# A selective-scan mixer with the causal convolution moved from VectorE to TensorE

## What was changed

The convolution is done by TensorE: sixteen matrices of 128 x 128 hold the tap weights on their diagonals, and four of them, applied to the input shifted by 0 to 3 positions, sum a block's convolution in PSUM. ScalarE copies the projection into `conv` behind three positions kept from the chunk before, and later evacuates the sums with the bias. The scan works in place: GpSimd writes db into a slot of one ring of six buffers, and VectorE scans over it (before: four db buffers and three h buffers). TensorE's order of products and the order of their evacuations are rewritten; a third transposed tile of a state now comes behind the step's MID products. Some of ScalarE's small work and the moments of the next input change their step.

```diff
-        MID = [["uT0", "uT1"], [], ["yT0", "yT1", "yT2", "yT3"], ["out0"],
-               ["out1"], ["out2"], ["out3"], [],
-               ["dti0"], ["dti1"], ["dt0"], ["dt2"],
-               ["xhT0", "xhT1"], ["rt0", "z2"], ["z3"], ["xnT0", "xnT1"]]
-        END = [[], [], ["xi0"], ["xi1"],
-               ["xi2"], ["xi3"], ["z0"], ["bc"],
-               [], ["ct"], ["dt1"], ["dt3"],
-               ["z1"], ["rt1"], [], []]
+        MID = [["uT0", "uT1"], [], ["yT0", "yT1"], ["cv0"],
+               ["cv1"], ["cv2"], ["cv3"], [],
+               ["dti1"], ["dt0"], ["dt2"], ["z0"],
+               ["xhT0", "xhT1"], ["z2"], ["rt1"], ["xnT0", "xnT1"]]
+        END = [["xi0"], ["xi1", "xi2"], ["yT2", "yT3"], ["out0", "xi3"],
+               ["out1"], ["out2"], ["out3"], ["dti0"],
+               ["bc"], ["ct", "dt1"], ["dt3"], ["z1"],
+               [], ["rt0"], ["z3"], []]
...
+            tap_diag = sb1("tap_diag", [P, TAPS, IB, P])
-            db = [sb1(f"db{k}", [P, IB, TC]) for k in range(NDB)]
-            h = [sb1(f"h{k}", [P, IB, TC]) for k in range(3)]
+            h = [sb1(f"h{k}", [P, IB, TC]) for k in range(NH)]     # NH = 6
...
-                        wait(pool, scan_done, scans(q, s - NDB))
-                        pool.tensor_tensor(db[ahead_ring(q, s)][:], du[par][:],
+                        if q * NS + s >= NH:
+                            earlier, state = divmod(q * NS + s - NH, NS)
+                            pool.wait_ge(ht_ready, added(earlier, state, tiles_added(state) - 1))
+                            pool.wait_ge(sum_done, q * NS + (s - NH + 1))
+                        pool.tensor_tensor(h[ring(q, s)][:], du[par][:],
...
-                    def keep_spill(q, nxt):
...
+                    def keep_tail(a, nxt):
+
+                        evacuated(act, a - 1, "xi2")
+                        evacuated(act, a - 1, "xi3")
+                        act.wait_ge(halo_loaded, a + 1)
+                        act.activation(spill[nxt][:], conv[:, :, TC:], ACT.Copy).then_inc(tail_kept, 1)
...
-                        if kind == "xi":
-                            act.activation(conv[:, k, 0:TC], bank[:], ACT.Identity,
-                                           scale=vecs[:, (TAPS - 1) * IB + k:(TAPS - 1) * IB + k + 1],
-                                           bias=vecs[:, CONVB + k:CONVB + k + 1]).then_inc(conv_begun, 1)
-                            return
+                            "xi": (conv[:, k, SPILL:], bank[:], ACT.Copy, {}),
+                            "cv": (u[:, k, :], bank[:], ACT.Identity, {"bias": vecs[:, CONVB + k:CONVB + k + 1]}),
...
+                                "cv": (bank[:], lambda j: tap_diag[:, j, k, :], lambda j: conv[:, k, j:j + TC], TAPS),
...
+                    for j in range(TAPS):
+                        for i in range(IB):
+                            dve.tensor_scalar(tap_diag[:, j, i, :], ident[:], vecs[:, j * IB + i:j * IB + i + 1], None,
+                                              ALU.mult).then_inc(diag_ready, 1)
...
-                        def tap(tile, j):
...
-                            done = dve.scalar_tensor_tensor(out=conv[:, tile, begin:begin + TC], in0=bank[:],
-                                                            scalar=vecs[:, j * IB + tile:j * IB + tile + 1],
-                                                            in1=conv[:, tile, begin:begin + TC],
-                                                            op0=ALU.mult, op1=ALU.add)
...
-                                if ahead and s == 12 and i == 0:
+                                if ahead and s == 7 and i == 1:
                                     moments_in()
-                                if pre and 3 <= s < 7 and i > 0:
-                                    tap(s - 3, i - 1)
```

More of the change, by code:

```diff
@@ L115, in mixer_moe @@
         xn_ready = sem("xn_ready")
-        conv_begun = sem("conv_begun")
-        taps_added = sem("taps_added")
-        spilled = sem("spilled")
+        diag_ready = sem("diag_ready")
+        halo_loaded = sem("halo_loaded")
+        tail_kept = sem("tail_kept")
         u_ready = sem("u_ready")
@@ L192, in mixer_moe @@
-        EVAC_M = [["yT0", "yT1"] if s == 2 else ["xhT0"] if s == 12 else ["rt0"] if s == 13 else [] for s in range(NS)]
+        MID = [["uT0", "uT1"], [], ["yT0", "yT1"], ["cv0"],
[6 more added lines that the diff above has]
+               [], ["rt0"], ["z3"], []]
@@ new lines, in mixer_moe @@
+        EVAC_A = [[], ["uT1", "xi0"], ["xi2"], ["yT2", "yT3"],
+                  ["out0", "xi3"], ["out1"], ["out2"], ["out3"],
+                  ["dti0"], ["bc"], ["ct", "dt1"], ["dt3"],
+                  ["z1"], ["xhT0"], ["z2", "rt0"], ["rt1", "z3"]]
+        EVAC_M = [["yT0"] if s == 2 else ["xhT1"] if s == 13 else [] for s in range(NS)]
+        EVAC_B = [["uT0"], ["xi1"], ["yT1"], ["cv0"],
+                  ["cv1"], ["cv2"], ["cv3"], [],
+                  ["dti1"], ["dt0"], ["dt2"], ["z0"],
+                  [], [], [], ["xnT0", "xnT1"]]
@@ L193, in mixer_moe @@
+        BANK = dict(uT0=0, uT1=1, xi0=0, xi1=1, xi2=0, yT0=1, yT1=0, yT2=1, yT3=0, cv0=1, out0=0, xi3=1,
+                    cv1=0, out1=1, cv2=0, out2=1, cv3=0, out3=1, dti0=0, dti1=1, bc=0, dt0=1, ct=0, dt1=1,
+                    dt2=0, dt3=1, z0=0, z1=1, xhT0=0, xhT1=1, z2=0, rt0=1, rt1=0, z3=1, xnT0=0, xnT1=1)
         ORDER = [name for s in range(NS) for name in MID[s] + END[s]]
@@ L241, in evacuated @@
             eng.wait_ge(mm_free[bank], earlier + 1)
+        NH = 6
         def ring(q, s):
[L245 to L251, removed]
+            return (q * NS + s) % NH
         def scans(q, s, i=IB - 1):
@@ L402, in _ @@
                                        base=0, pattern=[[-1, P]], channel_multiplier=1).then_inc(ident_ready, 1)
-                    pool.memset(conv[:, :, TC:], 0.0).then_inc(carry_zeroed, 1)
                     for k in range(2):
@@ L406, in _ @@
                     pool.memset(carry[:], 0.0).then_inc(carry_zeroed, 1)
-                    pool.wait_ge(carry_zeroed, 4)
+                    pool.wait_ge(carry_zeroed, 3)
                     pool.wait_ge(a_ready, 1)
@@ L425, in chunk @@
                                 c_times_h(q, s - 2)
-                            if pre and s == 7:
-                                keep_spill(q, nxt)
                             if post and s == 9:
@@ L433, in chunk @@
                                 newton(nt_mid, mv_mid, guess_mid, p * 2 + 2, norm_mid, p * 7 + 1)
-                            if ahead and s == 13:
+                            if ahead and s == 10:
                                 pool.wait_ge(aggr_in, c * TT + TT)
@@ L444, in chunk @@
                                                    ).then_inc(dt_ready, 1)
-                            if ahead and s == 14:
+                            if ahead and s == 12:
                                 newton(nt_in, mv_in, guess_in, c * 2 + 2, norm_in, c * 7 + 1)
@@ L523, in _ @@
                     act.wait_ge(a_ready, 2)
+                    act.wait_ge(carry_zeroed, 3)
                     def chunk(q):
@@ L549, in chunk @@
                                 if pre:
-                                    act.wait_ge(spilled, (a + 1) * 3)
-                                    act.activation(u[:], conv[:, :, 0:TC], ACT.Silu).then_inc(u_ready, 1)
+                                    evacuated(act, q, "cv0")
+                                    evacuated(act, q, "cv3")
+                                    act.activation(u[:], u[:], ACT.Silu).then_inc(u_ready, 1)
                                 if units:
-                                    evacuated(act, q - 1, "z0")
+                                    evacuated(act, q - 1, "z2")
                                     evacuated(act, q - 1, "z3")
@@ L562, in chunk @@
                                                ).then_inc(guess_mid, 1)
[L563 to L574, removed]
+                            if pre and s == 5:
+                                keep_tail(a, nxt)
+                            if ahead and s == 11:
                                 act.wait_ge(norm_in, c * 7 + 1)
@@ L579, in chunk @@
                                 act.activation(nt_in[:, 2, :], nt_in[:, 1, :], ACT.Exp, scale=-0.5).then_inc(guess_in, 1)
+                            if pre and s == 12:
+                                softplus_exp(q, a, 0)
+                            if pre and s == 13:
+                                softplus_log(a, 1)
+                            if units:
+                                decay(q, par, s, 2)
+                            for name in wanted(EVAC_M[s], q):
+                                evacuate(q, name)
+                            if post and s == 10:
+                                normalise_mid(q, p, (0, 1))
+                            if post and s == 11:
+                                normalise_mid(q, p, (2, 3))
+                            if pre and s == 12:
```

(76 more changed lines are left out.)

## The program it belongs to

```python
# mixer, on layernorm(x): x is 2 x 2048 x 256, D_INNER 512, D_STATE 16, D_CONV 4
xz = inputs @ W_in
x, z = jnp.split(xz, 2, axis=-1)
x = lax.conv_general_dilated(x, conv_w, window_strides=(1,), padding=[(D_CONV - 1, 0)],
        dimension_numbers=('NWC', 'WIO', 'NWC'), feature_group_count=D_INNER) + conv_b
x = jax.nn.silu(x)
dt_in, Bm, Cm = jnp.split(x @ W_x, [D_MODEL, D_MODEL + D_STATE], axis=-1)
dt = jax.nn.softplus(dt_in @ W_dt + b_dt)
# per state s: h = exp(dt * A) * h_before + dt * B * x ; y = sum over s of C * h, + x
y = _selective_scan(x, dt, -jnp.exp(A_log), Bm, Cm, D) * jax.nn.silu(z)
x = residual + y @ W_out
# then an RMS norm, a router, and 16 experts of 256 tokens each (fc1, gelu, fc2), all in float32
```

## The kernel as it stood

| | before |
|---|---|
| median of 3 runs | 1340.11 us (1339.73 to 1340.16) |
| the profiled execution | 1340.03 us, span 1338.3 us |
| VectorE (DVE) busy | 1158.6 us, 87% |
| GpSimd (POOL) busy | 1048.4 us, 78% |
| TensorE (PE) busy | 970.0 us, 72% |
| ScalarE (ACT) busy | 779.4 us, 58% |
| scans on VectorE | 512 of 1270 ns |
| db products on GpSimd | 128 of 4532 ns |

### One profiled run, no edit

One profiled execution on the slowest core, in us unless ns is written; L12 is line 12 of the kernel. 1 busy time (PEld: TensorE's weight loads), 2 busy tenths in 40 slices (PEclk: granted clock), 3 DMA queues, 4 the chain that ended last, 5 costly groups with the idle time before them and its releaser, 6 DMA issues. The chain is left out here.

```text
span 1338.3 us, 15727 instructions
## 1 busy us (share of the span) xinstructions
PE 970.0 (72%) x5193; PEld 675.1 (50%) x5193; DVE 1158.6 (87%) x1518; ACT 779.4 (58%) x1372; POOL 1048.4 (78%) x580
## 2 busy tenths in 40 slices
PE   4856868776876777687758777776756525899996
PEld 1333446445543644464445446444644413689995
DVE  3088899999999999999999999999999188799995
ACT  3545655685577567556855775675564210588884
POOL 1398799889898988997898989899996000578884
PEclk9978978997999799889979997998867756999998
DMA  3111212221122212122221221132121060477762
GB/s 116 49 60 48 61 53 74 72 84 64 59 66 80 75 48 90 56 75 67 90 64 60 65 79 58 47 91 69 59 75 49 32 251 0 157 234 242 244 180 33
DMA packets 72901, 116.30 MB, mean 87 GB/s; under 512 B 11722, under 2 KB 50292, under 8 KB 68596
## 3 DMA queue, kind: packets, MB, share of 16 engines
q1 hardware_dynamic: 65396, 106.38, 24.2%
q0 software_dynamic: 7168, 8.66, 3.5%
q10 hardware_dynamic: 256, 0.26, 0.1%
HBM read 101.64 MB, written 13.37 MB: 86 GB/s over the span
## 5 line engine op out<-in xcount | busy, mean ns | idle before, releaser
L893 DVE TENSOR_TENSOR_SCAN h<-dx,carry,db 128x512 f32<-128x512 f32 x512 | 637.3, 1270 | 82.1 <-POOL db L461 43.0
L461 POOL TENSOR_TENSOR db<-du,bb 128x2048 f32<-128x2048 f32 x128 | 580.0, 4532 | 1.6
L633 ACT ACTIVATE dx<-dt,a_sb 128x512 f32<-128x512 f32 x512 | 346.7, 688 | 272.2 <-DVE h L893 271.6
L724 PE MATMUL hT<-ident,h 128*128 128x128 f32 x1280 | 222.5, 314 | 249.1 <-DVE h L893 140.6
L724 PEld LDWEIGHTS hT<-ident,h 128*128 128x128 f32 x1280 | 161.4, 158 | 339.0 <-DVE h L893 192.9
L471 POOL TENSOR_TENSOR h<-h,cc 128x1024 f32<-128x1024 f32 (+1 forms) x128 | 232.6, 1817 | 25.5 <-ACT carry L627 25.4
L850 DVE SCALAR_TENSOR_TENSOR y<-hT,c_tok,y 128x512 f32<-128x512 f32 x296 | 214.5, 727 | 0.0
L742 PE MATMUL acc<-ident,h 128*128 128x128 f32 x768 | 121.1, 301 | 3.3 <-POOL h L471 3.3
L742 PEld LDWEIGHTS acc<-ident,h 128*128 128x128 f32 x768 | 105.3, 159 | 31.0 <-issue 23.3
L817 PE MATMUL mm<-u,w_x_sb 128*128 128x512 f32 (+1 forms) x192 | 99.6, 670 | 15.8 <-ACT u L551 15.8
L1390 POOL DMA_INDIRECT xe<-xhat_dram,idx_all x32 | 41.9, 1311 | 84.2 <-POOLq L1076 69.8
(11 more groups left out here) (203 smaller groups left out, 1573.9 us busy)
## 6 DMA issues: line engine op xcount, KB each, us to landing
bb<-b_scratch SPq DMA_DIRECT2D x128, 256.0 KB, 3.4
raw<-in_L_ffn_fc_weight_dram SPq DMA_DIRECT2D x32, 1024.0 KB, 6.3
cc<-b_scratch SPq DMA_DIRECT2D x128, 128.0 KB, 2.9
x_in<-in_L_attn_inputs_dram SPq DMA_DIRECT2D x8, 512.0 KB, 4.7
x_res<-in_L_attn_inputs_dram SPq DMA_DIRECT2D x8, 512.0 KB, 4.8
out_dram<-x_res SPq DMA_DIRECT2D x8, 512.0 KB, 4.0
xhat_dram<-xhat SPq DMA_DIRECT2D x8, 512.0 KB, 4.0
b_all<-in_L_ffn_fc_bias_dram SPq DMA_DIRECT2D x1, 2048.0 KB, 20.6
```

Of the source, the lines that this page charges most:

```text
L461: pool.tensor_tensor(db[ahead_ring(q, s)][:], du[par][:], bb[s % NBB][:].unsqueeze(1).broadcast_to([P, IB, TC]), ALU.mult).then_inc(db_rea ...
L633: act.activation(dx[i % 2][:], dt[par][:, i, :], ACT.Exp, scale=a_sb[:, i, s:s + 1]).then_inc(da_ready, 1)
L724: last = pe.transpose(hT[(n - 1) % 2][:, i * P:(i + 1) * P], h[ring(q, s)][:, i, t * P:(t + 1) * P], ident[:])
L893: dve.tensor_tensor_scan(h[ring(q, s)][:, i, :], dx[i % 2][:], db[ahead_ring(q, s)][:, i, :], carry[:, par, s, i:i + 1], ALU.mult, ALU.add ...
```

## Measured

The edit hardly moved the run time (+0.22%).

| | before | after |
|---|---|---|
| median of 12 runs | 1340.01 us (1338.35 to 1341.57) | 1342.88 us (1341.26 to 1344.18) |
| ratio, 95% interval | | 1.0022 (1.0013 to 1.0031) |
| span of the profiled execution | 1338.3 us | 1342.4 us |
| VectorE (DVE) busy | 1158.6 us | 1098.5 us |
| TensorE (PE) busy | 970.0 us | 1050.2 us |

The kernel became slightly slower, by 0.2%. VectorE lost 60 us of work, and the time did not follow.

What follows compares the result with a forecast made beforehand. VectorE (112.7 us) and GpSimd (110.1 us) were taken to limit a 120.6 us chunk in turns. A chunk falling to about 114 us saves 46 us over seven, the opening about zero: 1294 us, range 1280 to 1318.

Steps and rivals of the forecast that it cites:

- 46 us saved in the steady part: Over seven chunks: each goes from 120.6 to about 114 us, 6.6 us less, 46 us in all.
- VectorE's taps bound the steady part and made GpSimd wait: Steady chunk: VectorE busy 112.7 of 120.6 us; GpSimd waits about 5.4 us per chunk for the last tap.
- GpSimd's 110 us is the floor of a chunk: Steady chunk: GpSimd keeps its 110 us and becomes the floor, so at most 10.6 us per chunk can be gained.
- Four tap products cost TensorE about 8 us a chunk and fit into their steps: Tap steps: four matmuls per product take 1.98 us; moving input products out makes them fit, with steps 0 to 3 tight.
- TensorE goes from 91.4 to about 99 us busy per chunk: Steady chunk: the four added tap products bring TensorE's busy time from 91.4 to about 99 us.
- 3 to 5 us a chunk for late transposes and decays: Steady chunk: an allowance of 3 to 5 us for transposes and decays that come late.
- Asking for the next input's moments earlier: Steady chunk: moments asked for five steps earlier; GpSimd had waited 10.8 us in total for them; no separate gain given.
- The opening is even: Opening: loses serial ScalarE and VectorE turns, pays for sixteen small diagonal builds; net about zero.
- The strongest way to the other side: Steps 0 to 6: TensorE falls behind, each of seven chunks grows by 2.5 us, giving 1358 us; slower given 0.09.

## Looking back

### Why the prediction was wrong

It forecast 1294 us from 46 us saved in the steady part and nothing lost in the opening. Measured were 18.1 us saved and 21.6 us lost, and 1342.88 us in all, 0.2% slower than before. So of the 49 us between forecast and measurement 28 us lie in the steady part and 21.6 us in the opening.

The main cause of both is the time of the tap products on TensorE, which was put at little more than half its size and, in the opening, at nothing. With three of the four tap matmuls of each block left out of the changed kernel, and nothing else touched, it took 1289.99 us: the first scan could begin 12.4 us earlier, and the seven chunks that compute a next convolution were 40.6 us shorter.

What turned the sign is the opening, the work ahead of the first scan. There the length of the serial chain counts, for no scan runs beside it. The convolution of the first chunk went from two engines that worked beside the projections to tap products that TensorE runs in one line with them: from the first projection to the end of the SiLU it took 31.0 us in place of 16.8 us. With only this convolution put back on ScalarE and VectorE, the changed kernel took 1328.75 us, 0.8% faster than the kernel before (ratio 0.9916, 0.9899 to 0.9932). The rest of the opening's loss is read from the traces and was not tested alone: sixteen builds of diagonal matrices on VectorE, 3.2 us in all, stand ahead of the first moments and delay them by 2.9 us, and 4.4 us more pass between the SiLU and GpSimd's first product for the scan. In the new order ScalarE evacuates all of dt's products and two z products before it begins the first softplus there, at 77.3 us; before, it began the softplus between dt's evacuations.

Step by step:

- VectorE's taps bound the steady part and made GpSimd wait. Right: with two of the three taps per block left out of the kernel before, a chunk fell from 122.2 to 117.8 us and the kernel to 1307.14 us.
- GpSimd's 110 us is the floor of a chunk. Right in kind (it is 112 us from db to db), but the changed kernel did not come near it, with 120.2 us. With one tap matmul per block in place of four it did: 111.9 us busy of a chunk of 113.6 us.
- Four tap products cost TensorE about 8 us a chunk and fit into their steps. This step failed. They took 4 x 3.60 = 14.4 us in the trace, 13.7 us counted to the start of the next instruction. The row behind it was a projection shown as "x4, 1.98 us", which I read as four matmuls; it has two, and the trace lists each float32 matmul twice. The source said so: a projection loops over two slices of the contraction, a tap product over four taps. By this size a tap step needs 7.34 us of TensorE alone (it ran with no idle time at a granted clock of 1.00), against 8.00 us of the VectorE-bound step before, and the first of the four, which also holds an input projection, 9.7 us. That is above the 6.8 us of GpSimd's step, so TensorE became the limit there: it needed 31.7 us for four steps of GpSimd's that take 27.2 us. With one tap matmul per block in place of four the six steady chunks took 114.1 us each: 10 to 11 us of TensorE work cost 6.1 us of each chunk.
- TensorE goes from 91.4 to about 99 us busy per chunk. Near, but by luck: over six chunks its mean went from 91.9 to 100.4 us. The products added 13.7 us or more, and the other matmuls took less. Part of that is the granted clock, 0.92 to 0.95 in these chunks against 0.89 to 0.93 before; the rest is open. A mean of 100 us in a chunk of 120 us also hid four steps in which TensorE had no time left.
- 3 to 5 us a chunk for late transposes and decays. The mechanism was right and the size too low. VectorE waits 24.7 us for transposes over the steady part, where that group of instructions waited for nothing before, and 40.3 us for decays (30.9 us before), which in the tap steps ScalarE makes only after it has stood waiting for a tap product. In the end GpSimd, which was to be the floor, stood still for 7.8 us of a chunk of 119.9 us. Of these, 3.4 and 2.2 us were two waits just behind the tap steps; with one tap matmul per block in place of four, waits of these two kinds fell from 41.3 to 13.0 us over the steady part.
- Asking for the next input's moments earlier was named without a term of its own. Put back to their old steps in the changed kernel, the moments made it 1357.75 us, 2.0 us more in each steady chunk. That equals the whole steady gain. The move of the taps, the ring of six and the new order together gave nothing over those six chunks: GpSimd's wait of 6 us for the last tap went, and 5.6 us of waits behind the tap products came. The ring and the new order were not tried alone.
- The opening is even: shorter turns of ScalarE and VectorE against sixteen builds. This step failed and turned the sign. The turns that were saved are overlapped work (VectorE added taps to one block while TensorE made the next block and ScalarE evacuated another), and over 14 us of products came in their place.

The Trainium skill, "FP8 and Floating Point Precision", section "TensorE Precision Notes", says that true FP32 takes four passes through the array. An estimate from it, with one cycle for each of the 512 columns of a pass at 2.4 GHz, is 4 x 512 / 2.4 = 853 ns a matmul. The trace agrees: four took 3.43 us from start to the next instruction's start, 858 ns each. By the estimate sixteen matmuls are 13.7 us where the prediction wrote 8.

The strongest way to the other side that the prediction named, chunks that grow by 2.5 us because TensorE falls behind, did not happen: TensorE did fall behind, but chunks shrank by 2.0 us. The total went that way for the opening.

### What to carry to other kernels

Price an operation by work, not by the count in a merged row: check what one source-level matmul is in the trace (here two records, 0.86 us for 512 float32 columns) before multiplying. When work moves to an engine that shares a paced loop, add up that engine's work step by step, not over the loop, and compare each step with that of the next limit: 7.34 us, and 9.7 us in one step, against 6.8 us said that TensorE would take over. And price the opening apart from the steady part: there a move is judged by what it adds to the serial chain, where even 3.2 us of builds on an idle VectorE put off the scan by 2.9 us, so the two places may want different homes for the same operation.

### What the runs showed of the hardware

A float32 matmul of 128 x 128 by 512 columns took 0.86 us from start to start at a granted clock of 1.00 (four in 3.43 us), and the trace lists it as two matmuls of 590 to 596 ns whose modelled times overlap. The scan in place, which reads and writes the same buffer, took 1269 ns for 128x512, as with separate buffers (1270 ns). Over the six steady chunks the busier TensorE was granted a clock of 0.92 to 0.95, against 0.89 to 0.93 before, so the added products did not cost clock.
